# Rotary step of a fused attention kernel: one set of products and ScalarE copies of exchanged 32-partition blocks in place of two sets of products

### Which function is being tuned?

```python
xn = rms_norm(x, attn_norm_w)
q, k, v = jnp.split(xn @ to_qkv_w, 3, axis=-1)          # 16 heads of 64 columns
ang = jnp.repeat(pos[:, None] * inv[None, :], 2, axis=-1)
cos, sin = jnp.cos(ang), jnp.sin(ang)
def rope(t):
    z = t.reshape(t.shape[:-1] + (-1, 2))
    rh = jnp.stack([-z[..., 1], z[..., 0]], axis=-1).reshape(t.shape)
    return t * cos + rh * sin
q, k = rope(q), rope(k)
...
scores = jnp.einsum('bhid,bhjd->bhij', q, kf) * DH ** (-0.5)
```

### What was edited?

The columns of each head of q and k are laid out even ones first, then odd ones, in the weights, in the tables of cos and sin and in the persistent keys. The partner of a row is then 32 partitions away. w_rot and its products are gone. One PSUM bank now holds q and k of two pairs, so there are four steps where there were eight. In each, ScalarE copies the bank into rope_b in four blocks of 32 partitions, each from the neighbouring block; then VectorE multiplies the bank by cos into rope_a, and rope_b, now in SBUF, by sin in place. GpSimd adds as before. rope_a and rope_b are twice as large. All tables of PLACES are made anew, so that streams other than `local` also have another order.

```diff
 TensorE
-                        for p in range(PAIRS):
-                            yield 12 + 2 * p
...
-                            bank_free(pe, "qk", p)
-                            for n, (w, at) in enumerate(((w_qkv, 0), (w_qkv, E0), (w_rot, 0), (w_rot, E0))):
-                                last = mm(bank("qk", p)[:, n * W:(n + 1) * W], w[:, at + p * P:at + (p + 1) * P], xnT[:],
-                                          start=True, stop=True)
+                        for n in range(PAIRS // 2):
+                            yield 12 + 4 * n
...
+                            bank_free(pe, "qk", n)
+                            for i in range(2):
+                                for j, at in enumerate((0, E0)):
+                                    p = 2 * n + i
+                                    last = mm(bank("qk", n)[:, (2 * i + j) * W:(2 * i + j + 1) * W],
+                                              w_qkv[:, at + p * P:at + (p + 1) * P], xnT[:], start=True, stop=True)
                             last.then_inc(sem("qk"), 1)
 ScalarE
+                        for n in range(PAIRS // 2):
+                            yield 13 + 4 * n
+                            act.wait_ge(*nth("qk", n + 1))
+                            if n >= 2:
+                                act.wait_ge(*nth("roped", 6 * (n - 1)))
+                            for q in range(4):
+                                into, out_of = slice(32 * q, 32 * q + 32), slice(32 * (q ^ 1), 32 * (q ^ 1) + 32)
+                                last = nc.scalar.activation(rope_b[into, n % 2], bank("qk", n)[out_of, 0:4 * W].rearrange(
+                                    "p (i w) -> p i w", i=2), ACT.Copy)
+                            last.then_inc(sem("swapped"), 1)
 VectorE
-                        for p in range(PAIRS):
-                            yield 13 + 2 * p
-                            dve.wait_ge(*nth("qk", p + 1))
-                            if p >= 2:
-                                dve.wait_ge(*nth("roped", 3 * (p - 1)))
-                            v.tensor_tensor(rope_a[:, p % 2, :], bank("qk", p)[:, 0:2 * W], cos2[:], ALU.mult)
-                            v.tensor_tensor(rope_b[:, p % 2, :], bank("qk", p)[:, 2 * W:4 * W], sin2[:], ALU.mult).then_inc(sem("qk_out"), 1)
+                        both = lambda t: t.unsqueeze(1).to_broadcast([P, 2, 2 * W])
+                        for n in range(PAIRS // 2):
+                            yield 14 + 4 * n
+                            dve.wait_ge(*nth("swapped", n + 1))
+                            v.tensor_tensor(rope_a[:, n % 2], bank("qk", n)[:, 0:4 * W].rearrange("p (i w) -> p i w", i=2),
+                                            both(cos2[:]), ALU.mult).then_inc(sem("qk_out"), 1)
+                            v.tensor_tensor(rope_b[:, n % 2], rope_b[:, n % 2], both(sin2[:]), ALU.mult).then_inc(sem("turned"), 1)
 GpSimd
-                            yield 14 + 2 * p
-                            pool_eng.wait_ge(*nth("qk_out", p + 1))
-                            ra, rb = rope_a[:, p % 2, :], rope_b[:, p % 2, :]
+                            yield 15 + 2 * p
+                            pool_eng.wait_ge(*nth("qk_out", p // 2 + 1))
+                            pool_eng.wait_ge(*nth("turned", p // 2 + 1))
+                            ra, rb = rope_a[:, p // 2 % 2, p % 2], rope_b[:, p // 2 % 2, p % 2]
 constants and inputs
+    cos, sin = (t.reshape(DH0 // 2, 2, W).swapaxes(0, 1).reshape(DH0, W) for t in (cos, sin))
...
-    swapped = qkv[:, :2 * E0].reshape(D, E0, 2)[:, :, ::-1].reshape(D, 2 * E0)
+    parted = qkv[:, :2 * E0].reshape(D, 2 * H, DH0 // 2, 2).swapaxes(2, 3).reshape(D, 2 * E0)
```

More of the change, by code:

```diff
@@ L81 @@
     "bank_l": [
-        ("xn", 1, "dve", "local"), ("pool_ms", 1, "dve", "local"), ("mem", 1, "dve", "local"), ("qk", PAIRS, "dve", "local"),
+        ("xn", 1, "dve", "local"), ("pool_ms", 1, "dve", "local"), ("mem", 1, "dve", "local"), ("qk", PAIRS // 2, "dve", "local"),
         ("val0", 2, "act", "local"), ("score0", 4, "dve", "local"), ("probT0", 4, "act", "local"), ("oT0", 2, "act", "local"),
@@ L128 @@
             "local": (
[L129 to L133, removed]
[3 rows of a table added]
         },
@@ L136 @@
             "local": (
-                [2, 29, 31, 34.5, 36.5, 38.5, 40.5, 41, 43, 45, 47, 49, 51, 68],
-                [6.857, 28.72, 30.532, 34.792, 36.586, 38.714, 40.78, 41.34, 42.61, 43.88, 45.15, 46.712, 48.273,
-                 56.239]),
+                [2, 13, 17, 21, 25, 29, 31, 34.5, 36.5, 38.5, 40.5, 41, 43, 45, 47, 49, 51, 68],
+                [6.857, 12.816, 16.718, 20.619, 24.52, 28.341, 30.153, 34.413, 36.207, 38.335, 40.401, 40.961,
+                 42.231, 43.501, 44.771, 46.333, 47.894, 55.859]),
         },
@@ L142 @@
             "local": (
[L143 to L147, removed]
+                [2, 4, 5, 6, 7, 9, 11, 14, 18, 22, 26, 33, 35, 36.8, 37, 38.8, 39, 40.8, 42, 58, 59, 61, 63, 65, 67,
+                 69, 71.5],
+                [2.816, 3.939, 8.431, 8.521, 9.782, 10.653, 11.363, 14.845, 18.746, 22.647, 26.549, 31.9, 33.693,
+                 35.063, 35.821, 37.107, 37.865, 39.15, 41.051, 50.516, 50.879, 52.003, 52.621, 53.865, 55.317,
+                 56.366, 60.201]),
         },
@@ L162 @@
                 [0.2, 5, 50],
-                [1.2, 1.8, 5.688]),
+                [1.2, 1.8, 6.885]),
             "stacks1": (
                 [77.7, 89.1, 100.5, 111.9],
-                [22.716, 29.916, 37.717, 44.916]),
+                [19.094, 26.294, 34.094, 41.294]),
             "maxima1": (
                 [19.85, 32, 44.15, 56.3],
-                [37.117, 52.117, 53.092, 60.917]),
+                [33.494, 48.494, 51.471, 58.712]),
         },
@@ L173 @@
                 [0.1, 1.2, 45, 47, 49, 52, 54, 56],
-                [0, 0.675, 7.457, 9.746, 12.032, 15.237, 17.527, 19.816]),
+                [0, 0.675, 7.457, 9.746, 12.032, 15.662, 18.064, 20.315]),
             "local": (
[5 rows of a table removed]
[3 rows of a table added]
             "maxima1": (
@@ L192 @@
                 [0.6, 46, 48, 50, 53, 55, 57],
-                [0.371, 8.548, 10.836, 13.121, 16.6, 18.889, 21.178]),
+                [0.371, 8.548, 10.836, 13.121, 17.393, 19.377, 22.258]),
             "local": (
-                [2, 29, 31, 34.5, 36.5, 38.5, 40.5, 41, 43, 45, 47, 49, 51, 68],
-                [6.857, 32.154, 33.966, 38.226, 40.139, 42.205, 44.271, 44.831, 46.101, 47.371, 48.641, 50.244,
-                 51.806, 60.161]),
+                [2, 13, 17, 21, 25, 29, 31, 34.5, 36.5, 38.5, 40.5, 41, 43, 45, 47, 49, 51, 68],
+                [6.857, 15.455, 20.319, 24.374, 28.276, 32.096, 33.908, 38.168, 40.08, 42.146, 44.212, 44.772,
+                 46.042, 47.312, 48.582, 50.185, 51.791, 59.906]),
         },
@@ L201 @@
                 [1.8, 58.5],
-                [1.19, 2.434]),
+                [1.19, 4.159]),
             "local": (
[5 rows of a table removed]
[5 rows of a table added]
             "maxima1": (
@@ L220 @@
                 [6, 47, 49, 51],
-                [1.758, 9.746, 13.202, 19.725]),
+                [1.758, 9.746, 13.202, 16.103]),
             "local": (
[3 rows of a table removed]
[3 rows of a table added]
         },
@@ L234 @@
                 [0.2, 5, 50],
-                [1.2, 4.336, 44.775]),
+                [1.2, 2.743, 53.821]),
             "cross1": (
                 [14, 98],
-                [9.05, 85.901]),
+                [8.94, 86.249]),
             "stacks1": (
                 [77.7, 89.1, 100.5, 111.9],
-                [22.6, 29.8, 37, 51.975]),
+                [19.675, 26.875, 35.471, 46.021]),
             "maxima1": (
                 [19.85, 32, 44.15, 56.3],
-                [59.175, 59.775, 71.443, 84.59]),
+                [34.075, 53.221, 77.378, 85.049]),
         },
@@ L288 @@
                  45.35, 50, 66, 69, 72, 73.8, 75.6, 77.4, 78.2, 79.7, 81.2, 82.7, 87],
[5 rows of a table removed]
[5 rows of a table added]
             "prep1": (
                 [0.6, 46, 48, 50, 53, 55, 57],
[1 row of a table removed]
[1 row of a table added]
             "local": (
-                [2, 29, 31, 34.5, 36.5, 38.5, 40.5, 41, 43, 45, 47, 49, 51, 68],
-                [7.281, 32.146, 34.141, 38.784, 40.681, 42.718, 45.256, 45.816, 47.259, 49.233, 50.503, 52.065,
-                 53.626, 74.763]),
+                [2, 13, 17, 21, 25, 29, 31, 34.5, 36.5, 38.5, 40.5, 41, 43, 45, 47, 49, 51, 68],
+                [7.17, 16.259, 21.282, 26.251, 30.738, 35.136, 37.098, 42.028, 44.299, 46.576, 48.975, 49.535,
+                 50.868, 52.138, 53.408, 55.186, 56.748, 69.785]),
             "keys2": (
                 [98.7, 100.7, 102.7],
-                [48.125, 54.536, 58.633]),
+                [20.174, 24.183, 29.151]),
         },
         "vector": {
-            "local": (
[5 rows of a table removed]
             "prep1": (
                 [1.8, 58.5],
[1 row of a table removed]
+                [2.176, 56.6]),
```

(133 more changed lines are left out.)

8 lines of the change are left out of this document (2 added, 6 removed), and 688 rows, old and new, of the table PLACES.

### What did one profiled run look like?

One profiled execution on the slowest core, in us unless ns is written; L12 is line 12 of the kernel. 1 busy time (PEld: TensorE's weight loads), 2 busy tenths in 40 slices (PEclk: granted clock), 3 DMA queues, 4 the chain that ended last, 5 costly groups with the idle time before them and its releaser, 6 DMA issues. The chain is left out here.

```text
span 4138.4 us, 119122 instructions
## 1 busy us (share of the span) xinstructions
PE 3703.7 (89%) x45824; PEld 2658.9 (64%) x45824; DVE 3290.0 (79%) x7238; ACT 2310.4 (56%) x5089; POOL 1311.2 (32%) x1898
## 2 busy tenths in 40 slices
PE   4788999999999999999999999999999999999986
PEld 3456666666676666666666667666667666666654
DVE  3588888888888888888888888888888888888763
ACT  0345565555565555566555556555556555556653
POOL 2432333332333332333332233333233333233210
PEclk9999999999999999999999999999999999999997
DMA  2223233333223333323333223333322333332321
GB/s 68 64 65 77 59 80 85 84 86 78 70 67 84 85 85 78 73 63 85 85 86 84 70 64 80 85 84 86 78 70 67 84 85 85 78 73 64 85 73 43
DMA packets 226039, 315.09 MB, mean 76 GB/s; under 512 B 141814, under 2 KB 150888, under 8 KB 225372
## 3 DMA queue, kind: packets, MB, share of 16 engines
q1 hardware_dynamic: 225628, 308.59, 30.6%
HBM read 159.63 MB, written 6.55 MB: 40 GB/s over the span
## 5 line engine op out<-in xcount | busy, mean ns | idle before, releaser
L1841 ACT ACTIVATE prob<-unit 128x400 f32<-128x400 f32 x3072 | 1424.3, 502 | 886.2 <-PE unit L1529 780.6
L2033 DVE TENSOR_REDUCE mx<-rowmax 128x1 f32<-128x481 f32 (+3 forms) x2496 | 1548.6, 648 | 251.7 <-PE rowmax L1498 243.7
L1529 PE MATMUL unit<-q_stack,k_stack 128*128 128x200 bf16 x6144 | 919.4, 259 | 128.2 <-PEq L2360 123.8
L1498 PE MATMUL rowmax<-khi,q_rows 128*128 128x481 bf16 (+3 forms) x2496 | 878.7, 386 | 77.2 <-DVE mx L2033 74.0
L1529 PEld LDWEIGHTS unit<-q_stack,k_stack 128*128 128x128 bf16 x6144 | 541.4, 101 | 459.3 <-issue 240.7
L1540 PE MATMUL pv_acc<-prob,v_aug 128*9 128x100 f32 x24576 | 721.5, 254 | 13.0 <-ACT prob L1841 12.4
L1540 PEld LDWEIGHTS pv_acc<-prob,v_aug 128*9 128x9 f32 x24576 | 490.1, 91 | 265.9 <-issue 158.8
L1498 PEld LDWEIGHTS rowmax<-khi,q_rows 128*128 128x128 bf16 (+1 forms) x2496 | 248.4, 105 | 272.3 <-DVE mx L2033 133.3
L2281 POOL TENSOR_TENSOR kf<-kf,khi 128x481 f32<-128x481 f32 (+1 forms) x192 | 213.3, 1111 | 470.9 <-ACT kf L1809 466.3
L2269 POOL TENSOR_TENSOR stat_cross<-stat_cross,minus_half 100x1 f32<-100x1 f32 x96 | 53.1, 553 | 641.3 <-DVE stat_cross L1969 641.3
L2285 POOL TENSOR_TENSOR klo<-kf,kmid 128x481 bf16<-128x481 f32 (+1 forms) x192 | 212.1, 1105 | 15.4
(11 more groups left out here) (190 smaller groups left out, 6234.5 us busy)
## 6 DMA issues: line engine op xcount, KB each, us to landing
ctxT<-in_ctxT SPq DMA_DIRECT2D x160, 722.0 KB, 5.4
k_stack<-khi SPq DMA_DIRECT2D x1536, 45.1 KB, 2.1
k_stack<-kmid SPq DMA_DIRECT2D x1024, 45.1 KB, 2.1
k_stack<-klo SPq DMA_DIRECT2D x512, 45.1 KB, 2.1
ctxN<-in_ctx_main SPq DMA_DIRECT2D x32, 704.0 KB
q_stack<-q_parts SPq DMA_DIRECT2D x768, 12.5 KB
q_stack<-mrow SPq DMA_DIRECT2D x128, 0.8 KB
x<-in_x SPq DMA_DIRECT2D x32, 50.0 KB
```

Of the source, the lines that this page charges most:

```text
L1498: mm(rowmax[0:w, n % 2, 0:cw], flat[:, t * P:t * P + w], kpart[L, "hi"][:, at:at + cw], start=True, stop=True).then_inc(sem(f"max{L}_score ...
L1529: last = mm(unit[:, u % 2, i * 2 * T:(i + 1) * 2 * T], k_stack[:, p, at:at + P], qs[:, 2 * p * T:2 * (p + 1) * T], start=True, stop=True)
L1841: nc.scalar.activation(prob[u % PROBS][:], unit[:, u % 2, 0:GROUP * T], ACT.Exp, scale=scale).then_inc(sem(f"prob{L}"), 1)
L2033: v.tensor_reduce(mx[L][0:w, t, s:s + 1], rowmax[0:w, n % 2, 0:K_CUTS[s][1]], AX.X, ALU.max).then_inc(sem(f"max{L}_read"), 1)
```

### How fast was the old version?

| | before |
|---|---|
| time of the profiled execution | 4142.89 us |
| its span in the profile | 4138.4 us |
| TensorE (PE) busy | 3703.7 us, 89% |
| weight loads (PEld) busy | 2658.9 us, 64% |
| VectorE (DVE) busy | 3290.0 us, 79% |
| ScalarE (ACT) busy | 2310.4 us, 56% |
| GpSimd (POOL) busy | 1311.2 us, 32% |
| mean granted TensorE clock | 0.937 of full speed |

### What happened to the run time?

Change in run time: -0.38%.

The changed kernel takes 4128.98 us (median of 7 runs, 4125.16 to 4133.52) against 4142.92 us (7 runs, 4141.35 to 4151.29). The ratio is 0.9962, with a 95% interval of 0.9951 to 0.9974. That is 14 us less, where 88 were forecast.

The account below looks back on a forecast made before the run. TensorE was taken to bound the kernel: 110.6 us busy after the removal plus 12.4 of waits gives 123.0 us an iteration. That saves 83 to 90 us over 32 batches, plus one weight load: 4055 us, range 4000 to 4115.

Parts of the forecast that it names:

- 32 equal batches: Whole kernel: 2.6 to 2.8 us less in each iteration, over 32 batches 83 to 90 us.
- TensorE bounds the kernel: Loop iteration of about 125.6 us: TensorE is busy for 115.6, VectorE for 104.5, ScalarE for 73.6.
- its busy time falls by the removed products: TensorE in each loop iteration: busy time goes from 115.6 to 110.6 us without the products with w_rot.
- The term of 5.0 us: TensorE, products with w_rot: 160.2 us in 32 batches, so 5.0 us leave each iteration.
- the ten idle microseconds: TensorE's idle time in a loop iteration: ten us of small waits spread over many streams.
- two microseconds of new waits: TensorE in each iteration: 2 us of new waits beside the ten of before, 12.4 us of waits in all.
- The costs of the rotary step: Rotary step: 16 ScalarE copies a batch at 495 ns, about 8 us; VectorE multiplications of 404 columns at about 580 ns.
- ScalarE's room: ScalarE in each iteration: the copies take it to some 82 us, and it has idle time for them.
- The strongest way to the other side: Four copy blocks each stall TensorE about 1.5 us; 6 us of new waits, 4170 us; slower by over 0.2%: chance 0.07.
- the second half of that sentence: Other streams' new orders fit no better; with the copy stalls, 6 us of new waits outweigh the 5.0 removed.

### Why was the prediction right in its direction and wrong in its size?

**The time.** Forecast were 4055 us, in a range of 4000 to 4115; measured were 4128.98 us, 0.38% below the kernel before. The main cause is the place that the new order gives to another stream's work. In the stream prep1, which prepares a batch's keys and values, three groups of eight products make the values (value products). They now stand at the very end of each iteration, in its tail: the stretch behind the last product of weighted sums (pv_acc), where TensorE mostly runs at half clock and the engines meet at a barrier. With these three groups alone moved 14 to 21 us earlier, and the rotary step untouched, the changed kernel took 4064.5 us. That is 64.5 of the 74 us that were missing. With the same groups alone moved to the end in the kernel before, that kernel took 4365.9 us, 220 us more. That the direction came out right owes little to the forecast's reasoning, which put the whole gain into 32 equal batches. Of the 11.2 us between the two profiled spans the 27 periods of the loop gave 2.5; 9.9 came from the four filling iterations and 2.5 from the time up to the first load of x, and 3.6 were lost behind the last start.

**That TensorE bounds the kernel, and that its busy time falls by the removed products: the step that failed.** It was argued that an iteration keeps TensorE busy for some 115 us and that removing 5.0 leaves 110.6, and the sum had no term for the new order of the other streams. The products with w_rot did go, but TensorE's busy time fell only from 3703.7 to 3698.8 us. The value products took 422 ns each in place of 284, since they ran at half clock in the tail, 79.8 us more in all, and the time of TensorE at half clock grew from 13.6 to 20.5 us of an iteration. Busy time was read as a fixed amount of work, but it depends on the clock, and the clock on the order. With the value products back in the body, the stretch from an iteration's start to its tail, busy time is 3590.9 us, 112.8 below the kernel before. The term of 5.0 us was itself too large. It is the 160.2 us counted for the products with w_rot over 32 batches, and neighbouring groups of products overlap in that count: in the trace before, one begins at 1890.56 us and counts 0.61 us, and the next begins at 1891.01. All rotary products together fell from 276.7 to 140.2 us, 4.3 us a batch.

**That the ten idle microseconds are small waits spread over many streams.** They are not: between 1853.6 and 1865.6 us of the trace before, the last 12 us of an iteration, TensorE is busy for 4.93 us, so that 7.1 us of the idle time lie in one place, at the barrier at the end. Two windows of 6 us would have shown it, with the granted clock at 0.87 and 0.50 there. The windows of 125 and 126 us that the forecast used are also longer than an iteration: the starts are 122.95 us apart.

**That two microseconds of new waits are enough.** In the body it was pessimistic: the body fell by 7.3 us where at most 7.7 us of products left it (4.3 of the rotary step, 3.4 of values). Of the whole iteration it was far off, since the tail grew by as much as the body lost, from 9.4 to 16.7 us. The period is 122.86 us where 123.0 was written, but it came from 122.95 and not from 125.6, so that this agreement is chance.

**The costs of the rotary step.** These held: a copy takes 498 ns (495 forecast), the multiplications 573 and 585 ns (580). ScalarE's room was there too, with 79.6 us busy in an iteration after. The copies do cost time. With one copy in place of four, which leaves out the exchange, the kernel took 4087.4 us, 41.6 less than the changed one, and its tail stayed at 16.5 us. This and the 64.5 us of the value products can't be added up, as no run had both. TensorE waited for exponentials for 37.1 us after and 16.2 before.

**The strongest way to the other side** that the forecast named was bursts of copies that stall TensorE in an order that doesn't fit. In the changed kernel this is small, 21 us more of waits on exponentials than before. It is what happens when the same rotary step is put into the old order by hand: 4346.0 us, with 161 us of TensorE's waits on exponentials and 20.5 us of an iteration at half clock. What became of the sum was the second half of that sentence, that the new orders of the other streams fit no better, and it was priced too low.

**The clock.** In one iteration of the trace after, the granted clock is 1.00 up to 1830.9 us, 0.50 (1.2 GHz of 2.4) to 1834.4, 1.00 again to 1837.8 and 0.50 to 1854.8, which is 5.1 us into the next iteration. The weighted sums end at 1832.95, so that the first fall comes 2 us before the tail. TensorE was busy for all 3.40 us ahead of it, most of it with 32 products of 8 columns each, and for 1.36 of the 3.40 us ahead of the second. The Trainium skill, TensorE: Matmul & The Clock Gate, Part 1: The HAM clock gate, says that "the default state is throttled, and activity releases the throttle". The trace agrees in that the clock came back at 1854.8, when TensorE had been busy without a gap from 1849.8 on, with 48 products in 6.00 us. It also shows that a busy TensorE can stay at half clock: of the 6 us from 1837.8 on it counts as busy for 5.21, with 20 products, and the clock stays at 0.50.

**What stays open.** The tail is 7.3 us longer than before the change, and how much of that is the half clock was measured only in a neighbouring kernel. With one copy in place of four, two iterations ran the whole tail at full clock, with the same 44 products and with the value products still last: it took 13.4 us in place of 16.5. So the half clock costs about 3.1 us there, and at full clock the tail is still longer than the 9.4 us of the kernel before. In the changed kernel a group of eight value products takes 2.05 us in the tail and 1.14 once moved, so the clock accounts for about three times 0.91, 2.7 of the 5.3 us that the tail lost when they moved (an estimate). With them moved the tail is still 2.0 us longer than before the change. In the traces the product that turns the output of the self-attention in the stream cross1 stands behind 48 weighted sums and starts 2.3 us after that attention's last product after the change, against 0.6 before. That was read, not tried. Why the half clock begins and ends where it does in each order stays open too. And a gain of the rotary step alone can't be stated: the two runs that paired one kernel's rotary step with the other's order took 4346.0 and 4351.9 us, so step and order are one design.

### What carries over to other kernels?

In a loop that ends at a barrier, read the last and first 10 us by themselves, with the granted clock, before summing busy time over an iteration: here a group of eight products took 1.13 us in the dense part and 2.05 us behind it, where it also lengthened the iteration. When a change comes with a new order of everything, compare the groups that the change doesn't touch. One of them at 422 ns in place of 284 led to the cause. And before a group's busy time is taken off a sum, look at when the next group starts: a group counted as 0.61 us was followed by the next after 0.45. Put independent work (here products that only the next iteration needs) ahead of the final dependent chain, and leave nothing behind that chain.

### What was not expected of the hardware?

- Three groups of eight products, moved 14 to 21 us within an iteration of some 120 us, changed a kernel by 64.5 us (1.6%) and three such groups, moved to the end, another by 220 us (5.3%). In the second, 14.8 us more of each iteration ran at half clock.
- In the kernel with one copy in place of four, 2 of 27 iterations ran the whole tail at full clock and took 118.6 us, where the median is 121.9. The same program in the same execution ran its tail at either clock.
- Before and after the change the loop has nearly the same period (122.95 and 122.86 us), and after it every iteration of the loop from the third on takes 122.83 to 122.94 us, with the half clock at the same place in each. With the value products in the body the periods alternate between 119.7 and 121.6 us, and the time at half clock between 10.5 and 15.8 us. Whether the clock holds the loop at one period wasn't tried.
- A ScalarE copy of 404 columns takes 498 ns on 32 partitions and 507 ns on 128: the columns set its time, so four blocks cost four copies.
